# Cell weights loaded during the second pass, five edge blocks beside the first attention, and the first late group prepared in the cell's last slot

**Profiler page.** The page is one execution under the profiler, slowest core; times in us unless marked ns, Lnnn a source line. Parts: engine busy times, 40 slices in busy tenths (PEclk is TensorE's granted clock), DMA queues, the critical chain, the costliest instruction groups (busy, mean ns, idle before and its releaser), DMA issues. The chain is left out here.

```text
span 4196.3 us, 74122 instructions
## 1 busy us (share of the span) xinstructions
PE 3931.6 (94%) x21542; PEld 3103.7 (74%) x21543; DVE 2689.6 (64%) x6459; ACT 1962.6 (47%) x3120; POOL 1636.5 (39%) x1585
## 2 busy tenths in 40 slices
PE   0699899999999999799999789999999999999999
PEld 0355576667777676587788668888888888888888
DVE  7555566666666666587788566566665656565655
ACT  5444323323222322232322266666666666666666
POOL 2466677777777777477777100000000000000000
PEclk9999999999999999899999889999999999999999
DMA  7666444444444443455555320000000000000000
GB/s 251 205 204 206 152 128 129 139 130 129 130 135 128 137 130 117 132 181 169 174 179 180 96 77 21 11 20 10 20 10 20 10 20 10 20 10 16 14 10 18
DMA packets 250551, 407.06 MB, mean 97 GB/s; under 512 B 43320, under 2 KB 185984, under 8 KB 250368
## 3 DMA queue, kind: packets, MB, share of 16 engines
q0 software_dynamic: 75072, 205.10, 16.7%
q1 hardware_dynamic: 172448, 195.76, 14.4%
q10 hardware_dynamic: 2848, 4.19, 0.3%
HBM read 326.01 MB, written 78.91 MB: 96 GB/s over the span
## 5 line engine op out<-in xcount | busy, mean ns | idle before, releaser
L637 POOL DMA_INDIRECT mix_msg<-xn_pairs,mix_edge_b x900 | 926.9, 1030 | 295.5 <-issue 275.6
L2209 DVE TENSOR_TENSOR moe_act_lo<-moe_act,moe_act_hi 128x512 fp32r<-128x512 f32 (+1 forms) x800 | 540.2, 683 | 511.2 <-ACT moe_act_hi L2077 508.8
L2077 ACT ACTIVATE moe_act<-moe_ps_h,moe_shift,moe_scale 128x512 f32<-128x512 f32 (+1 forms) x800 | 618.1, 773 | 392.8 <-PE moe_ps_h L1928 352.9
L2077 ACT ACTIVATE moe_act_hi<-moe_ps_h,moe_shift,moe_scale 128x512 fp32r<-128x512 f32 (+1 forms) x800 | 611.3, 764 | 0.0
L1352 POOL DMA_INDIRECT gru_msg<-xn_pairs,gru_edge x452 | 469.8, 1039 | 176.4 <-issue 147.4
L1928 PE MATMUL moe_ps_y<-moe_w_hi,moe_act_hi 128*128 128x256 f32 x1568 | 440.9, 281 | 6.0 <-DVE moe_x L2215 3.2
L1928 PE MATMUL moe_ps_y<-moe_w_lo,moe_act_hi 128*128 128x256 f32 x1568 | 438.0, 279 | 0.0
L1928 PE MATMUL moe_ps_y<-moe_w_hi,moe_act_lo 128*128 128x256 f32 x1568 | 437.5, 279 | 0.0
L2222 DVE SCALAR_TENSOR_TENSOR moe_x<-moe_ps_y,moe_gate,moe_x 128x256 f32<-128x256 f32 x784 | 325.5, 478 | 127.4 <-PE moe_ps_y L1928 127.4
L830 PE MATMUL mix_ps_pc<-mix_w,mix_h 128*128 128x256 f32 x1600 | 358.0, 379 | 0.5 <-issue 0.3
L673 PE MATMUL mix_ps_seg<-mix_msg,mix_hot 128*128 128x272 f16 x1308 | 311.5, 280 | 22.1 <-DVE mix_hot L1029 14.6
(11 more groups left out here) (248 smaller groups left out, 7690.0 us busy)
## 6 DMA issues: line engine op xcount, KB each, us to landing
mix_msg<-xn_pairs,mix_edge_b POOLq DMA_INDIRECT x900
xn_turned<-mix_xT SPq DMA_DIRECT2D x26, 512.0 KB, 3.7
mix_xT<-xn_turned SPq DMA_DIRECT2D x26, 512.0 KB
mix_xn<-xn_rows SPq DMA_DIRECT2D x25, 512.0 KB, 4.3
gru_xT<-xn_turned SPq DMA_DIRECT2D x25, 512.0 KB, 3.7
gru_raw<-in_x SPq DMA_DIRECT2D x25, 512.0 KB, 4.6
gru_raw<-mid_rows SPq DMA_DIRECT2D x25, 512.0 KB, 5.9
all_rows<-gru_raw SPq DMA_DIRECT2D x25, 512.0 KB, 3.3
```

The lines of the kernel that those rows point to most:

```text
L637: pool.indirect_dma_start(msg[c.place][:, k, 0:2 * D], None, d["pairs"], bass.IndirectOffsetOnAxis(edge[c.u][:, c.q, 0, k:k + 1], 0)).then ...
L2077: ins = act.activation(t[:, b, 0:tiles * P], p_h[l][b][:, 0:tiles * P], ACT.Relu, scale=scale[:, l, c:c + 1], bias=shift[:, l, c:c + 1])
L2209: dve.tensor_tensor(act_lo[l][e % 2][:, b, 0:tiles * P], act_f[l][:, b, 0:tiles * P], act_hi[l][e % 2][:, b, 0:tiles * P].bitcast(F32), AL ...
```

**Starting point.**

| | us |
|---|---|
| time, median of 3 runs | 4199.29 |
| lowest and highest | 4195.82, 4200.48 |
| the profiled execution's own time | 4198.69 |
| its span in the profile | 4196.3 |
| VectorE starts on the last result of the second pass | 1700.64 |
| first gate product of the cell | 1733.50 |
| first DMA of the experts | 2419.4 |

**Task.**

```python
def _gru_cell(x, h, w_ih, w_hh, b_ih, b_hh):
    gi = x @ w_ih.T + b_ih
    gh = h @ w_hh.T + b_hh
    i_r, i_z, i_n = jnp.split(gi, 3, axis=-1)
    h_r, h_z, h_n = jnp.split(gh, 3, axis=-1)
    r = jax.nn.sigmoid(i_r + h_r)
    z = jax.nn.sigmoid(i_z + h_z)
    n = jnp.tanh(i_n + r * h_n)
    return (1.0 - z) * n + z * h
# _L0_gnn_ref, 12500 nodes of 256, 200000 edges sorted by destination:
msg = h[edge_src] + relvectors[edge_rel]
red = jax.ops.segment_sum(msg, edge_dst, num_segments=h.shape[0])
return _gru_cell(red, h, w_ih, w_hh, b_ih, b_hh)
# _L0_mix_ref: linear attention, then a feed-forward layer, both with a layer norm
# _L0_ffn_ref: eight experts, weighted by a softmax
xn = _layernorm(x, axis=-1)
x = x + gnn(xn) + mix(xn)
x = x + experts(_layernorm(x, axis=-1))
```

**Patch.** The two gate matrices get a room of their own that outlives the mix phase, and they are loaded in the last group of the second pass, when the matrices that shared the room (w1, wq, wo) have been used for the last time. At the cell's start, their splits and that of group 0's inputs are done in another order. Five blocks instead of three are summed beside the lone attention, so that the cell has two fewer (111 instead of 113). The loop's first group is prepared in slot 23, after the last sums have been added, and each turn of the loop prepares the next one; the last turn prepares one that nobody uses.

```diff
-QA, QP, QB, QC = (2, 2), 3, (9, 9), (5, 5)
+QA, QP, QB, QC = (2, 2), 5, (9, 9), (5, 5)
...
 # mix phase, sync
                 each_group(sp, group_b)
+                sp.wait_ge(q_mm, KT * GROUPS)
+                sp.wait_ge(wo_mm, GROUPS)
+                sp.wait_ge(ff1_mm, FT * GROUPS)
+                for s, weights in ((1, a["w_hhT"]), (0, a["w_ihT"])):
+                    sp.dma_start(keep["room"][:, s * KT * 3 * D:(s + 1) * KT * 3 * D].rearrange("p (k n) -> p k n", k=KT),
+                                 weights.rearrange("(k p) n -> p k n", p=P)).then_inc(keep["cell_w_in"][s], 16)
...
 # mix phase, tensor
                 project_out(0, after=True)
+                segment(IN_P.at(0, 0, 3), alone=True)
+                segment(IN_P.at(0, 0, 4), alone=True)
...
 # mix phase, vector
                 attention(0)
-                edges_p(2)
+                for q in range(2, QP):
+                    edges_p(q)
                 attended(0)
...
 # cell, sync
                 edges(0, 0)
-                for s, weights in ((0, a["w_ihT"]), (1, a["w_hhT"])):
-                    sp.dma_start(raw[s], weights.rearrange(feats, p=P)).then_inc(w_in[s], 16)
                 sp.wait_ge(set_up, 2)
...
-                    if not final(g):
-                        sp.wait_ge(g_done, KT * g)
-                        sp.dma_start(xT[1 - u][:, :, :], d["xnT"][g + 1]).then_inc(xT_in[1 - u], 16)
+                    sp.wait_ge(g_done, KT * g)
+                    if final(g):
+                        sp.wait_ge(redo_steps, REDO_STEPS)
+                    after = to_redo(sp, 0) if final(g) else g + 1
+                    sp.dma_start(xT[1 - u][:, :, :], d["xnT"][after]).then_inc(xT_in[1 - u], 16)
...
                 with sp.Fori(0, count) as r:
-                    g = sp.snap(at, min_val=0, max_val=GROUPS - 1)
-                    sp.reg_add(at, at, 1)
-                    sp.dma_start(xT[0][:, :, :], d["xnT"][g]).then_inc(redo_in, 16)
+                    g = to_redo(sp, r)
+                    after = to_redo(sp, r + 1)
                     sp.dma_start(x, rows(a["x"], g)).then_inc(redo_in, 16)
                     sp.dma_start(mid, rows(d["mid"], g)).then_inc(redo_in, 16)
+                    sp.wait_ge(g_done, KT * (LAST + 2) + r * KT)
+                    sp.dma_start(xT[0][:, :, :], d["xnT"][after]).then_inc(xT_in[0], 16)
                     sp.wait_ge(sum_done, LAST + 2 + r)
...
 # cell, tensor
-                turn_back(LAST, LAST + 1)
+                turn_back(LAST, LAST + 2)
                 pe.wait_ge(redo_steps, REDO_STEPS)
                 count = pe.value_load(redo[0:1, 1:2], min_val=1, max_val=GROUPS)
                 with pe.Fori(0, count) as r:
                     n = r + (LAST + 1)
-                    pe.wait_ge(redo_in, 48 * (r + 1))
-                    counts(n, n)
-                    messages(n)
-                    relations(n)
                     for b in range(KT):
                         hidden_new(n, 0, b)
                         reset_gate(n, 0, b)
                         input_new(n, 0, b)
                         update_gate(n, 0, b)
                     turn_back(n, n + 1)
+                    counts(n + 1, n + 1)
+                    messages(n + 1)
+                    relations(n + 1)
...
 # cell, scalar: its start
                 take(0, 0)
-                act.wait_ge(c_in, 96)
+                high_weights(1)
+                act.wait_ge(xT_in[0], 16)
+                high_x(0, 0)
+                act.wait_ge(rel_in, 48)
                 act.activation(rel3[:, :], rel[:, :], ACT.Copy).then_inc(rel_split, 1)
                 turned_counts(0)
-                for s in range(2):
-                    act.wait_ge(w_in[s], 16)
-                    act.activation(w_hi[s][:, :, :], raw[s], ACT.Copy).then_inc(w_high, 1)
-                act.wait_ge(xT_in[0], 16)
-                high_x(0, 0)
+                high_weights(0)
                 high_r(0)
...
 # cell, vector: its start is put in the order low_counts, w_hh, x, relations, bias, w_ih,
 # first_late, low_r; slot 23 and the loop:
                     candidate(g, 0)
+                    if final(g):
+                        add_rest(flushed)
+                        dve.wait_ge(flushed, 1)
...
                     for b in range(KT):
                         candidate(n, b)
                         blend(n, 0, b)
+                    dve.wait_ge(redo_in, r * 32 + 32)
+                    add_mix(n)
                     add_gru(n)
+                    low_counts(n + 1, dve.value_load(order[0:1, bass.ds(r + 1, 1)], min_val=0, max_val=GROUPS - 1))
+                    low_x(n + 1, 0)
+                    low_r(n + 1)
```

More of the change, by code:

```diff
@@ L124 @@
 IN_A = Blocks(QA, GROUPS, 0)
-IN_P = Blocks((QP, 0), 1, PAIRS * SA + sum(QA) + QB[0], IN_A.used, 1)
-IN_B = Blocks(QB, GROUPS, sum(QA), IN_P.used, 1)
+IN_P = Blocks((QP, 0), 1, PAIRS * SA + sum(QA) + QB[0], IN_A.used, 2)
+IN_B = Blocks(QB, GROUPS, sum(QA), IN_P.used, 2)
 IN_C = Blocks(QC, GROUPS - 1, 0)
@@ L282 @@
 MIX_LOADS = 10
+ROOM = 2 * KT * 3 * D
 def mix_weights(nc, ctx, keep):
@@ L289, in mix_weights, with shared_room @@
     keep["mix_w"] = {n: m.sb(n, shape, F32) for n, shape in (
-        ("wkv", [P, KT, 2 * D]), ("wq", [P, KT, D]), ("wo", [P, KT, D]), ("w1", [P, KT, FF]),
-        ("w2", [P, FT, D]), ("bkv", [P, 2 * D]), ("row5", [P, 5, D]),
+        ("wkv", [P, KT, 2 * D]), ("w2", [P, FT, D]), ("bkv", [P, 2 * D]), ("row5", [P, 5, D]),
         ("col", [P, 3 * KT + FT]))}
+def shared_room(keep):
+    at = 0
+    for name, n in (("w1", FF), ("wq", D), ("wo", D)):
+        keep["mix_w"][name] = keep["room"][:, at:at + KT * n].rearrange("p (k n) -> p k n", k=KT)
+        at += KT * n
+    assert at == ROOM
 def load_mix_weights(eng, a, keep):
@@ L1217, in gru_phase @@
         m = Names(nc, ctx, "gru")
-        room = [m.sb(f"raw{s}", [P, KT * 3 * D], F32) for s in range(2)]
+        room = [keep["room"][:, s * KT * 3 * D:(s + 1) * KT * 3 * D] for s in range(2)]
         raw = [room[s][:, :].rearrange("p (k n) -> p k n", k=KT) for s in range(2)]
@@ L1239, in gru_phase @@
         late, limit = (gT[:, k, 0:TAIL].bitcast(I32) for k in range(2))
-        redo = m.sb("redo", [P, 2], I32)
+        redo = m.sb("redo", [P, 2 + GROUPS + 1], I32)
+        order = redo[:, 2:2 + GROUPS + 1]
         px = m.ps("px", [P, KT * G])
@@ L1248, in gru_phase @@
         seg = m.ps("seg", [P, 2, 2 * D])
-        w_in = [m.sem(f"w_in{s}") for s in range(2)]
-        c_in = m.sem("c_in")
+        w_in = keep["cell_w_in"]
+        rel_in, c_in = m.sem("rel_in"), m.sem("c_in")
         w_split, w_high = m.sem("w_split"), m.sem("w_high")
@@ L1267, in gru_phase @@
         LAST = GROUPS - 2
-        REDO_STEPS = 6
+        REDO_STEPS = 8
         def final(g):
@@ L1278, in present, with to_redo @@
             return not (isinstance(g, int) and IN_C.start(g // 2, g % 2) + q >= TAIL)
+        assert not present(LAST, 0) and LAST % 2 == 1
+        def to_redo(eng, r):
+            return eng.value_load(order[0:1, bass.ds(r, 1)], min_val=0, max_val=GROUPS - 1)
         with nc.Block() as block:
@@ L1292, in _ @@
                 edges(0, 0)
-                for s, weights in ((0, a["w_ihT"]), (1, a["w_hhT"])):
-                    sp.dma_start(raw[s], weights.rearrange(feats, p=P)).then_inc(w_in[s], 16)
                 sp.wait_ge(set_up, 2)
                 for band in range(0, STACK, BAND):
-                    sp.dma_start(rel[band:band + RELS, :], a["rel"]).then_inc(c_in, 16)
+                    sp.dma_start(rel[band:band + RELS, :], a["rel"]).then_inc(rel_in, 16)
                 sp.dma_start(xT[0][:, :, :], d["xnT"][0]).then_inc(xT_in[0], 16)
@@ L1324, in _ @@
                 sp.wait_ge(stored, 16 * (LAST + 1))
-                sp.wait_ge(redo_steps, REDO_STEPS)
-                first = sp.value_load(redo[0:1, 0:1], min_val=0, max_val=GROUPS - 1)
                 count = sp.value_load(redo[0:1, 1:2], min_val=1, max_val=GROUPS)
-                at = sp.alloc_register("sp_redo")
-                sp.reg_mov(at, first)
                 with sp.Fori(0, count) as r:
-                    g = sp.snap(at, min_val=0, max_val=GROUPS - 1)
-                    sp.reg_add(at, at, 1)
-                    sp.dma_start(xT[0][:, :, :], d["xnT"][g]).then_inc(redo_in, 16)
+                    g = to_redo(sp, r)
+                    after = to_redo(sp, r + 1)
                     sp.dma_start(x, rows(a["x"], g)).then_inc(redo_in, 16)
                     sp.dma_start(mid, rows(d["mid"], g)).then_inc(redo_in, 16)
+                    sp.wait_ge(g_done, KT * (LAST + 2) + r * KT)
+                    sp.dma_start(xT[0][:, :, :], d["xnT"][after]).then_inc(xT_in[0], 16)
                     sp.wait_ge(sum_done, LAST + 2 + r)
                     sp.dma_start(rows(d["all"], g), mid).then_inc(stored, 16)
-                    sp.wait_ge(stored, 16 * (LAST + 2 + r))
+                    sp.wait_ge(stored, 16 * (LAST + 2) + r * 16)
```

(72 more changed lines are left out.)

**After the run.** Change in run time: +0.37%.

| | before | after |
|---|---|---|
| time, median of 7 runs | 4195.82 us | 4212.63 us |
| lowest and highest | 4191.88, 4200.48 | 4206.07, 4216.81 |
| span of the profiled execution | 4196.3 us | 4210.2 us |

The ratio is 1.0037, with a 95% interval of 1.0028 to 1.0046: the change costs some 16 us.

The account below looks back on a forecast made before the run. TensorE (94% busy) was taken to bound the kernel, so its idle time at the cell's two ends counted. Gains of 15.5 + 3 + 2.3, about 21 us, gave 4178 us, range 4169 to 4189.

Parts of the forecast that it names:

- The step on the two blocks: Lone attention and slot 22: two blocks move into TensorE's and GpSimd's idle time there, gaining 2.3 us of matmuls.
- strongest way to no gain: Second pass: eight extra gathers delay it 10.6 us, the loop's useless preparation costs 10 us; 4197 us (within 0.2%: 0.07).
- The early weight load: Before the cell: the weights are there at its start; no cost was counted for loading them.
- the cell's start: Cell's first group: messages start near 1723, products near 1728.5 instead of 1733.50; 4.5 us, of which 3 counted.
- The fear that GpSimd would take part of it back: Cell: GpSimd gathers without pause and starts no earlier, so TensorE may catch up; 3 us counted of 4.5.
- preparing the loop's group a slot earlier: Cell's end: preparing it in slot 23 removes TensorE's wait and cold start; about 20 us, net 15.5 us.
- The preparation that nobody uses: Loop's last turn: counts, messages, relations and splits for no group outlast the store, costing about 4.5 us more.
- block term: Slot 22: two blocks fewer, about 1.15 us of matmuls each, a gain of 2.3 us in the sum.

**Why the prediction was wrong.**

Forecast were 4178 us, 4169 to 4189, and faster with 0.91. Measured were 4212.63 us beside 4195.82 for the kernel before: slower, which had a chance of 0.02.

**The main cause is where the experts' loop of TensorE stands in the program.** The prediction's sum had only terms where the change acts; it took the experts, 1,774 us of unchanged code, as fixed, and this step failed. The change adds 29 TensorE instructions ahead of them. Each of the ten branches back in their loop (1,727 instructions) then took 3.4 to 3.7 us instead of 0.22, TensorE stood idle for some 1.6 us of it, waiting for nothing that the profile shows, the instruction queue moved nine packets of 16.4 KB from one branch to the next where it had moved none, and the phase took 17.8 us more. Shifting the kernel before by 64 instructions that compute nothing, with no part of the change, made it 17.9 us slower, with 154 packets in all instead of 63. Shifting the changed kernel by 192 instructions in its first idle time brought the turns back from 144.3 to 142.45 us and the kernel to 4189.62 us, 6 us under the kernel before. Counted from its place in the kernel before, the same loop was fetched anew in each turn at 29 and at 64 instructions further on, and not at 0, at 221 (192 on top of the 29) and at 225 (196 on top of them): there the branch back took 0.21 to 0.22 us, and no packet of code moved for ten turns. Which places are good by a rule, why nine packets move, and why they move at all in the one place and not in the other, no run shows.

**The step on the two blocks was the second one that missed.** The prediction put the matmuls of the two further blocks beside the lone attention into a TensorE wait of 7.92 us and their gathers into a GpSimd pause of 7.79 us, and gained 2.3 us of matmuls in the cell. The matmuls did fit: the lone attention ended no later than before. The gathers did not. GpSimd began the second pass's 900 gathers 17.7 us later. It had 24.1 us of pauses in them before and 1.8 after, which would have covered that, but the gathers' own time rose by 15.5 us, from 1.030 to 1.047 us each, so the last one started 13.4 us later, and TensorE waited for rows: 19.8 us in the pass instead of 2.6. The 23 groups from the pass's second load of rows to its last took 13.2 us longer. The gain in the cell was small too: the slot that the two blocks left went from 21.00 to 20.06 us. With three blocks instead of five, and the code shifted so that the loop was cured in both, the kernel took 15.5 us less where the shifting instructions stood behind the second pass and 12.4 us less where they stood in TensorE's first idle time, and the mean gather was 1.027 to 1.030 us again. The prediction had this as its strongest way to no gain, "GpSimd paces the second pass", with 10.6 us for eight gathers more, and gave it too small a chance; it came out near that price (13.4 us), though by longer gathers more than by eight further ones. Why a gather is longer then stays open: 114 of the 900 take 1.3 us and over instead of 97, and VectorE is busy through 84% of the time of those and through 57% of that of the others (94% and 57% in the kernel before), but no run separated this.

**The early weight load was taken as free.** It moves 1.5 MB while the last gathers are under way. With five blocks, whose last gathers are late, the stretch from the pass's last load of rows to its last store took 5.5 us more than in the kernel before; with the load held back until the last block was summed that was gone (101.46 us instead of 107.0, and 3 to 8 us of the kernel's time), and with three blocks it did not arise (101.16 and 101.37 us).

**Where the change acts, the mechanisms held and the sizes did not.** At the cell's start 4.5 us were forecast, 3 of them to keep: the stretch from the last store to the first gate product fell from 23.85 to 17.03 us, 6.8 us, more than forecast. The prediction left the split of the relations waiting for its loads as before; it came 10.8 us behind the last store's issue instead of 14.7. No weights stood in the queue ahead of those loads any more, which is the likely reason, but no run separated it. The fear that GpSimd would take part of it back was not borne out: TensorE's waits for gathered rows in the cell were 3.8 us before and 2.6 us after. For preparing the loop's group a slot earlier 15.5 us net were forecast. From the turning behind the last slot (23) to the experts' first DMA there were 49.8 us before and 34.9 after, 14.9 us less, and that slot, from turning to turning, grew from 11.6 to 14.1 us by the work moved into it: 12.4 us net. The preparation that nobody uses cost more than the 4.5 us put down: the experts' first load came 11.1 us after the cell's last store was issued, and 3.5 us after it before the change, 7.6 us more.

**The sum.** With three blocks and the code shifted in TensorE's first idle time, so with the two causes of loss taken out, the kernel took 4177.19 us, 18.4 us under the kernel before. The forecast without its block term was 18.5 us. (It was counted from 4199.29 us, the median of three runs; that of seven is 3.5 us lower.) So close a match is partly luck: by the profiles the cell's start gave 7.2 us where 3 were forecast, and the rest of the cell 12.5 where 15.5 were. What failed beyond these sizes was the step from the terms to the whole, which left out a pass paced by its gathers and a loop whose code has a place.

**What to carry to other kernels.**

When a change adds or removes instructions ahead of a long loop, look at the loop's period and at the packets of the instruction queues before believing any sum; an "issue" wait once a turn in unchanged code, here of 1.6 us, is the sign. Test with increments of an unused semaphore in the engine's idle time, and measure what they cost: 196 of them behind the second pass cost 14 us, 192 in the norm phase nothing that shows. And before handing work to an engine in a pause of its own, add up all the pauses that it has until the end of the next stage: here 22 of 24 us of them went, and the gathers, longer by 15.5 us in all, had no slack left.

**What the runs showed of the hardware.**

- The experts' loop of TensorE, 1,727 instructions, moved no packet of the instruction queue from its first branch back to its last in six of the eight kernels (63 or 64 packets of q8 in the whole kernel), and 90, nine a turn, in the two where it stood 29 and 64 instructions further on than before (153 and 154 packets). The branch back took 0.21 to 0.22 us in the six and 3.3 to 3.9 us in the two. There the stall of the engine was 1.6 us on the mean (1.9 at most), and a turn was 1.6 to 2.2 us longer, once 3.7.
- TensorE's sequencer took 0.15 us for one semaphore increment that stands by itself: 196 of them ran from 1711.9 to 1741.9 us, 64 of them from 1692.8 to 1702.5 us.
- Gathers of the same size took 1.027 to 1.030 us on the mean in the second pass of all four profiled kernels with three blocks beside the attention, and 1.044 to 1.047 us in all four with five.
